# Attention scores as one fp32 product of q and k instead of three fp32r products of split parts

**Trace summary.** One profiled execution on the slowest core, in us unless ns is written; L12 is line 12 of the kernel. 1 busy time (PEld: TensorE's weight loads), 2 busy tenths in 40 slices (PEclk: granted clock), 3 DMA queues, 4 the chain that ended last, 5 costly groups with the idle time before them and its releaser, 6 DMA issues.

```text
span 594.7 us, 12503 instructions
## 1 busy us (share of the span) xinstructions
PE 563.5 (95%) x4384; PEld 470.7 (79%) x4384; DVE 389.9 (66%) x900; ACT 311.1 (52%) x980; POOL 294.2 (49%) x319
## 2 busy tenths in 40 slices
PE   8768589999999999999999999999999999999995
PEld 7757488888888788888887788888888788878763
DVE  4464877767668667777668767777668746644552
ACT  1412335763567535862567535863567537655661
POOL 3362276265635665264635665274635653532351
PEclk9966899999999999999999999999999999999998
DMA  6900000000000000001000000000000000000000
GB/s 237 420 17 1 7 4 1 2 7 13 2 1 2 28 0 0 0 0 26 0 0 0 26 0 0 0 0 26 0 0 0 18 1 1 2 11 1 1 10 9
DMA packets 5900, 13.00 MB, mean 22 GB/s; under 512 B 784, under 2 KB 4464, under 8 KB 5104
## 3 DMA queue, kind: packets, MB, share of 16 engines
q1 hardware_dynamic: 5872, 12.62, 5.8%
HBM read 11.57 MB, written 1.05 MB: 21 GB/s over the span
## 4 chain that ended last, share of the span: by engine, by line
PE 75%; POOL 10%; issue 6%; DVE 6%; ACT 2%; POOLq 0%; DVEq 0%; ACTq 0%
PE qk_ps L1129 9%; PE s_ps L1155 8%; PE qk_ps L1130 8%; PE o_ps L1180 7%; PE t_ps L1168 7%; PE scr L1143 6%; POOL prob L470 6%; PE scr L1095 5%; PE scr L1189 5%; PE scr L1023 5%; PE scr L1055 4%; PE scr L1016 3%; PE scr L1083 2%; POOL chain L429 2%; PE o_ps L1263 2%
## 5 line engine op out<-in xcount | busy, mean ns | idle before, releaser
L470 POOL TENSOR_TENSOR prob<-prob,rden 128x512 f32<-128x512 f32 x128 | 136.4, 1087 | 129.5 <-DVE rden L871 129.5
L599 ACT ACTIVATE prob<-s_ps,nmax 128x256 f32<-128x256 f32 x256 | 119.4, 477 | 77.1 <-DVE nmax L863 77.1
L863 DVE TENSOR_REDUCE nmax<-s_ps 128x2 f32<-128x512 f32 x128 | 82.4, 686 | 43.9 <-PE s_ps L1155 43.9
L1129 PE MATMUL qk_ps<-z_sb,wqk_sb 128*128 128x128 f32 x512 | 103.9, 285 | 0.3 <-DVE z_sb L850 0.3
L1130 PE MATMUL qk_ps<-u_sb,wqk_sb 128*128 128x128 f32 x512 | 99.8, 277 | 0.0
L1129 PEld LDWEIGHTS qk_ps<-z_sb,wqk_sb 128*128 128x128 f32 x512 | 78.5, 193 | 5.5 <-issue 0.6
L1130 PEld LDWEIGHTS qk_ps<-u_sb,wqk_sb 128*128 128x128 f32 x512 | 78.6, 194 | 0.0
L429 POOL TENSOR_TENSOR chain<-states,kr_sb 128x512 f32<-128x512 f32 x32 | 41.5, 1302 | 69.8 <-DVE states L778 69.8
L856 DVE SCALAR_TENSOR_TENSOR q_lo<-qk_ps,cst,q_hi 128x256 fp32r<-128x256 f32 x64 | 30.8, 481 | 67.1 <-ACT k_hi L592 67.0
L1168 PE MATMUL t_ps<-ident,prob 128*128 128x128 f32 x512 | 68.6, 274 | 3.2 <-POOL prob L470 3.2
L1180 PE MATMUL o_ps<-probT,v_sb 128*64 128x256 f32 x512 | 69.4, 392 | 0.0
(11 more groups left out here) (141 smaller groups left out, 1082.2 us busy)
## 6 DMA issues: line engine op xcount, KB each, us to landing
l0w_sb<-in_l0w SPq DMA_DIRECT2D x2, 1024.0 KB, 6.1
wqk_sb<-in_wqkv SPq DMA_DIRECT2D x1, 2048.0 KB, 11.1
wqk_sb<-in_winj SPq DMA_DIRECT2D x1, 2048.0 KB, 16.7
x_sb<-in_x SPq DMA_DIRECT2D x8, 128.0 KB, 2.2
u_in<-in_ctx_in SPq DMA_DIRECT2D x8, 128.0 KB, 2.2
prob<-in_wqkv SPq DMA_DIRECT2D x1, 1024.0 KB, 19.0
probT<-in_winj SPq DMA_DIRECT2D x1, 1024.0 KB, 21.0
out_z<-o_sb SPq DMA_DIRECT2D x8, 128.0 KB, 1.7
```

Source lines behind the costliest of these rows:

```text
L470: pool.tensor_tensor(x, x, r, ALU.mult).then_inc(norm_s, 1)
L599: last = act.activation(prob[:, par, h, it, :], s_ps[h][:, it, :], ACT.Exp, bias=nmax[:, par, h, it:it + 1], accum_out=prob_sum[:, par, h, ...
L863: dve.tensor_reduce(nmax[:, p % 2, h, :], s_ps[h][:, :, :], AX.X, ALU.max, negate=True).then_inc(max_s, 1)
L1129: pe.matmul(dst, wqk_sb[:, 0, lt, o], z_sb[:, lt * P:(lt + 1) * P], start=True, stop=False)
```

**Old kernel.**

- median of 3 runs: 595.93 us (594.73 to 598.01)
- profiled execution: its own time / its span: 596.38 us / 594.7 us
- PE busy: 563.5 us (95%)
- DVE busy: 389.9 us (66%)
- ACT busy: 311.1 us (52%)
- POOL busy: 294.2 us (49%)
- mean granted TensorE clock: 0.971

**Reference program.**

```python
h = einsum('od,bdl->bol', Wqkv_i, z1ss_i) + einsum('od,bdl->bol', Winj_i, u1ss_i)   # i: two halves of the 256 columns
q, k, v = split(h, 3, axis=1)            # 16 heads of 64, 256 positions each
rq = q + r_w_bias
score = einsum('bndi,bndj->bnij', rq, k) * 64 ** -0.5
prob = softmax(score, axis=-1)
attn_vec = einsum('bnij,bndj->bndi', prob, v)
# output projection, residual, layer norm
```

**Modification.** The two tiles q_sb and k_sb in fp32 take the place of the four split tiles. ACT evicts q and k into them; DVE's two subtractions and their slots in its order are gone; PE makes one fp32 product per head and half of the queries, on the 64 partitions of that head. The split of the weights of v keeps its engines, but its parts get names of their own in the order of `pro1`, the second low part now after `vr3` instead of after `vr1`. The short dummy matmuls are keyed by section: four that had stood under `red`, which `pro0` does not contain, are now made ahead of `red` in `pro1`.

```diff
-        q_hi = sb("q_hi", [P, 2, E], F32R)
-        q_lo = sb("q_lo", [P, 2, E], F32R)
-        k_hi = sb("k_hi", [P, 2, E], F32R)
-        k_lo = sb("k_lo", [P, 2, E], F32R)
+        q_sb = sb("q_sb", [P, 2, E])
+        k_sb = sb("k_sb", [P, 2, E])
...
-                act.activation(q_hi[:, par, :], qk_ps[:, 0, :], ACT.Identity, bias=col("q_bias", p))
-                act.activation(k_hi[:, par, :], qk_ps[:, 1, :], ACT.Copy, scale=SCALE).then_inc(qk_hi_s, 1)
+                act.activation(q_sb[:, par, :], qk_ps[:, 0, :], ACT.Identity, bias=col("q_bias", p))
+                act.activation(k_sb[:, par, :], qk_ps[:, 1, :], ACT.Copy, scale=SCALE).then_inc(qk_s, 1)
...
-            def qk_out(g, p):
-
-                par = p % 2
-                dve.wait_ge(qk_hi_s, NP * g + p + 1)
-                dve.scalar_tensor_tensor(q_lo[:, par, :], qk_ps[:, 0, :], col("q_bias", p), q_hi[:, par, :], ALU.add,
-                                         ALU.subtract)
-                dve.scalar_tensor_tensor(k_lo[:, par, :], qk_ps[:, 1, :], SCALE, k_hi[:, par, :], ALU.mult,
-                                         ALU.subtract).then_inc(qk_s, 1)
...
-                if name in ("xT", "vr1"):
-                    n = ("xT", "vr1").index(name)
+                if name in ("lo0", "lo1"):
+                    n = int(name[2])
                     dve.wait_ge(wv_hi_s, n + 1)
                     dve.tensor_tensor(wv_lo[:, n, :, :], wv_in[n], wv_hi[:, n, :, :], ALU.subtract).then_inc(wv_lo_s, 1)
...
                 for it in range(ET):
-                    for i, (q, k) in enumerate(((q_hi, k_hi), (q_hi, k_lo), (q_lo, k_hi))):
-                        for h in range(2):
-                            rows = slice(h * DH, (h + 1) * DH)
-                            last = pe.matmul(s_ps[h][:, it, :], q[rows, p % 2, it * P:(it + 1) * P], k[rows, p % 2, :],
-                                             start=(i == 0), stop=(i == 2))
-                            if it == ET - 1 and i == 2:
-                                last.then_inc(score_s, 1)
+                    for h in range(2):
+                        rows = slice(h * DH, (h + 1) * DH)
+                        last = pe.matmul(s_ps[h][:, it, :], q_sb[rows, p % 2, it * P:(it + 1) * P], k_sb[rows, p % 2, :],
+                                         start=True, stop=True)
+                        if it == ET - 1:
+                            last.then_inc(score_s, 1)
...
+            def fill(section, name):
+
+                for _ in range(FILL.get((section, name), 0)):
+                    pe.matmul(o_ps[:, 0:P], ident[:, :], ident[:, :], start=True, stop=True)
```

More of the change, by code:

```diff
@@ L63 @@
 LATE = ["Y'", "YT'", "yst'", "yn'", "OT'"]
-NO_SCRATCH = ["yst'", "yn'", "split", "ln1", "xhat", "scan0", "scan1", "scan2", "scan3", "hrstd", "xhat2", "takex"]
+NO_SCRATCH = ["yst'", "yn'", "split", "ln1", "xhat", "scan0", "scan1", "scan2", "scan3", "hrstd", "xhat2", "takex",
+              "hi0", "hi1", "lo0", "lo1"]
 SCHEDULE = {(0, 'start'): ['ln1', 'xhat', 'split', 'red'], (0, 'a'): ['xT'], (0, 'b'): ["Y'"], (0, 'c'): ['V00', 'mixin'], (1, 'a'): ['mix0', 'hrstd', 'mix1'], (1, 'b'): ['attT', 'V01'], (2, 'a'): ['wo', 'mix2'], (2, 'b'): ['xhat2'], (2, 'c'): ['dec1', "YT'"], (3, 'a'): ['dec2'], (3, 'b'): ['x2T'], (3, 'c'): ['kr', 'vg', 'V10'], (4, 'a'): ['vr0', 'scan0'], (4, 'b'): ['vr1'], (4, 'c'): ['vr2'], (5, 'a'): ['scan1', "yst'"], (5, 'b'): ["yn'"], (5, 'c'): ['V11'], (6, 'a'): ['scan2'], (7, 'a'): ['takex', 'kkrr', "OT'"], (7, 'b'): ['vr3'], (7, 'c'): ['scan3', 'ffn']}
@@ L69 @@
          for name in SCHEDULE.get((p, phase), [])]
-BEFORE = {'pro0': ['ln1', 'xhat', 'xT', 'takex', 'mixin', 'mix0', 'mix1', 'mix2', 'dec1', 'dec2', 'kr', 'vg', 'vr0', 'vr1', 'scan0', 'scan1', 'vr2', 'vr3', 'scan2', 'scan3'], 'pro1': ['ln1', 'red', 'xhat', 'xT', 'mixin', 'mix0', 'hrstd', 'mix1', 'attT', 'mix2', 'dec1', 'wo', 'dec2', 'kr', 'xhat2', 'x2T', 'vg', 'kkrr', 'vr0', 'scan0', 'vr1', 'scan1', 'ffn', 'vr2', 'takex', 'vr3', 'scan2', 'scan3']}
+BEFORE = {'pro0': ['ln1', 'xhat', 'xT', 'takex', 'mixin', 'mix0', 'mix1', 'mix2', 'dec1', 'dec2', 'kr', 'vg', 'vr0', 'vr1', 'scan0', 'scan1', 'vr2', 'vr3', 'scan2', 'scan3'], 'pro1': ['ln1', 'red', 'hi0', 'xhat', 'xT', 'lo0', 'mixin', 'mix0', 'hrstd', 'mix1', 'attT', 'mix2', 'dec1', 'wo', 'dec2', 'kr', 'xhat2', 'x2T', 'vg', 'kkrr', 'vr0', 'scan0', 'vr1', 'scan1', 'ffn', 'hi1', 'vr2', 'takex', 'vr3', 'lo1', 'scan2', 'scan3']}
 HOLDS = {
-    "pro0": FRONT, "pro1": FRONT + BACK, "first": FRONT + BACK + L1_STAGES,
+    "pro0": FRONT, "pro1": FRONT + BACK + ["hi0", "lo0", "hi1", "lo1"], "first": FRONT + BACK + L1_STAGES,
     "loop": FRONT + BACK + L1_STAGES + LATE, "pre": BACK + L1_STAGES + LATE, "last": L1_STAGES + LATE, "tail": LATE,
 }
-FILL = {'xT': 9, 'mixin': 10, 'mix0': 5, 'dec1': 4, 'dec2': 3, 'vr0': 4, 'vr1': 2, 'vr2': 3, 'red': 4}
-SLOTS = {'pe': ['scores', 'a', 'project', 'turn', 'b', 'attend', 'c'], 'act': ['exp0', 'a', 'qk', 'exp1', 'b', 'turned', 'attended', 'c'], 'dve': ['max0', 'max1', 'a', 'qk', 'b', 'sums', 'turned', 'c'], 'pool': ['a', 'b', 'norm', 'c'], 'pe0': ['attend6', 'turn', 'project', 'start', 'attend7'], 'act0': ['turned', 'attend6', 'qk', 'start', 'attend7'], 'dve0': ['turned', 'qk', 'start']}
+FILL = {('pro0', 'xT'): 9, ('pro0', 'mixin'): 10, ('pro0', 'mix0'): 5, ('pro0', 'dec1'): 4, ('pro0', 'dec2'): 3, ('pro0', 'vr0'): 4, ('pro0', 'vr1'): 2, ('pro0', 'vr2'): 3, ('pro1', 'red'): 4}
+SLOTS = {'pe': ['scores', 'a', 'project', 'turn', 'b', 'attend', 'c'], 'act': ['exp0', 'a', 'qk', 'exp1', 'b', 'turned', 'attended', 'c'], 'dve': ['max0', 'max1', 'a', 'b', 'sums', 'turned', 'c'], 'pool': ['a', 'b', 'norm', 'c'], 'pe0': ['attend6', 'turn', 'project', 'start', 'attend7'], 'act0': ['turned', 'attend6', 'qk', 'start', 'attend7'], 'dve0': ['turned', 'start']}
 SECTIONS = {
@@ L251, in rwkv_then_attention @@
         proj_s = sem("proj_s")
-        qk_hi_s = sem("qk_hi_s")
         qk_s = sem("qk_s")
@@ L675, in _ @@
                 stage("pro1", -1, name)
-                if name in ("red", "ffn"):
-                    n = ("red", "ffn").index(name)
+                if name in ("hi0", "hi1"):
+                    n = int(name[2])
                     act.wait_ge((in_wv0, in_wv1)[n], 16)
@@ L956, in step @@
                         turned(b - 1, NP - 1)
-                    if w == "qk":
-                        qk_out(b, 0)
                 for p in range(NP):
@@ L967, in step @@
                                 stage(section, b, name)
-                        if w == "qk" and p < NP - 1:
-                            qk_out(b, p + 1)
                         if w == "sums":
@@ L1260, in _ @@
             pe.wait_ge(setup, START_STEPS)
+            def fill(section, name):
+                for _ in range(FILL.get((section, name), 0)):
+                    pe.matmul(o_ps[:, 0:P], ident[:, :], ident[:, :], start=True, stop=True)
             for name in BEFORE["pro0"]:
-                for _ in range(FILL.get(name, 0)):
-                    pe.matmul(o_ps[:, 0:P], ident[:, :], ident[:, :], start=True, stop=True)
+                fill("pro0", name)
                 if name == "mixin":
@@ L1269, in _ @@
             for name in BEFORE["pro1"]:
+                fill("pro1", name)
                 if name == "red":
```

**Forecast.** The prediction took PE as the bound where the change acts. It summed 595.9 + 7.0 (scores) - 3 (DVE's relief) + 0.5 (dummy matmuls and later low part) to about 600.5 us, range 590 to 610 us.

**Effect.** The kernel now needs 1.8% more time.

The kernel takes 606.51 us (median of 4 runs, 604.99 to 607.79) against 595.41 us before: a ratio of 1.0177 with a 95% interval of 1.0133 to 1.0222, or 11.1 us more. The profiled execution took 607.79 us, its span is 606.1 us.

A forecast was written before the change was run, and what follows sets the result against it.

The forecast's parts named there:

- What bounds the kernel: Where the change acts, PE is the bound, busy 59.77 of 60 us between 300 and 360 us; only the last stretch leaves it idle.
- The size of the new product: Each pair's scores, priced like the attention product, go from 0.90 to 1.01 us on PE; 64 pairs add 7.0 us.
- Whether row halves overlap: In the scores, the two heads' fp32 products on different row halves overlap, as the attention product's column halves do.
- the slow case: In the scores, fp32 row halves do not overlap at all: 64 x 0.84 us, about 647 us; chance one in twelve.
- DVE's relief: DVE's lost work per pair, mostly worthless, saves 3 us through waits at the last batch's start and small waits elsewhere.
- the extra dummy matmuls and the later low part of the weights of v: Four dummy matmuls ahead of `red` and the later low part of the v weights cost 0.5 us, an estimate.

**Why the prediction was right in direction and bound, and where its sum was off.**

**The main cause, shown.** The change makes TensorE's share of the work longer, and TensorE is the bound. A pair's scores hold it for 1.06 us as one fp32 product per head and half, against 0.90 us as three fp32r products; 64 pairs make 10.2 of the 11.1 us. From the first scores of one batch of eight pairs to those of the next it took 67.12 us before and 68.37 us after, at a granted clock of 1.00. With three fp32r products put back in the changed kernel, all made of the rounded q and k, it took 595.36 us, the time of before, and 67.12 us for a batch; with the fp32 product alone put in the kernel before, DVE's (VectorE's) subtractions kept, it took 606.91 us, the time of the changed one, and 68.37 us for a batch.

**What bounds the kernel: right.** The prediction took TensorE as the bound since it was busy 59.77 of 60 us. After the change it is again, while VectorE's busy time fell from 389.9 to 341.4 us. One reading beside it was wrong: the prediction said that only the last stretch leaves TensorE idle. In the kernel before it was also idle for 13.2 of the first 60 us:

```profile
0.00:60.00 60.00, 46.81 (x268) 41.70 (x269) 29.91 (x72) 13.35 (x28) 23.78 (x39) 0.80 0.43 167
```

That did not move the sum, since the scores are not made there.

**The size of the new product: the mis-sized step.** The prediction took the price of four fp32 products in row halves from the attention product, four of the same size in column halves, 1.01 us, and got 64 x 0.11 = 7.0 us. It measured 1.06 us and 10.2 us. The price falls into parts that the rows show. Four products of 256 columns on the full array take 2 x 0.87 us; in two halves side by side that would be 0.87 us, and the way into the row halves adds 0.19 us. That second part is the difference between the scores made over the full array (1.73 us) and those with both heads on one half (1.92 us). 0.87 + 0.19 = 1.06 us, as measured. If the old scores pay the same 0.19 us, 0.71 us is left, six turns of 0.118 us (a turn is one fp32r product on each row half), and their starts in the kernel before are 0.11 to 0.12 us apart:

```profile
161.68 0.28 PE L1155 MATMUL s_ps<-k_hi,q_lo 64*128 64x256 f32 x2
161.80 0.28 PE L1155 MATMUL s_ps<-k_hi,q_hi 64*128 64x256 f32 x2
161.91 0.28 PE L1155 MATMUL s_ps<-k_lo,q_hi 64*128 64x256 f32 x2
```

The full array agrees: six fp32r products of 512 columns hold it for 1.39 us, 0.116 us for 256 columns, where a fp32 product of 256 columns takes 0.435 us. So the change trades 0.71 for 0.87 us of streaming, as the matmuls' time without the way in is called here. The attention product's 1.01 us holds 0.14 us beyond the streaming, and that difference of 0.05 us, 64 times, is the 3.2 us missed. The Trainium skill, FP8 and Floating Point Precision, TensorE Precision Notes, says that true FP32 makes four passes through the array. By that rule the change replaces three passes with four, and the trace agrees in size: each row half then makes 8 passes for a pair, 0.87 / 8 = 0.109 us each, and made 6 before, 0.71 / 6 = 0.118 us each. The Trainium skill, TensorEngine Tiling (Array Packing), Key Properties, says that changing the tiling mode drains the TensorE; the 0.19 us in and 0.20 us out agree.

**Whether row halves overlap: right.** The prediction gave the case that they do not one chance in twelve, at about 647 us. With both heads forced onto one half, so that nothing can overlap, the scores took 1.92 us and the kernel 657.06 us: had the halves not overlapped, the slow case would have been real, and somewhat slower than was said, as 1.74 us for four products in a row leaves out the way into the row half.

**What DVE's relief brings: too much was expected.** The prediction gave it 3 us, and 0.5 us to the extra dummy matmuls and the later low part of the weights of v. With the relief and those moves but three fp32r products, the kernel stood at 0.9982 of before (0.9958 to 1.0006): all of it together gains 1 us as the likeliest, 2.5 us at most. At the start of the last batch, where 0.82 us of VectorE's work stood on the chain of waits, only 0.67 us was gained, since an attention product of 1.01 us that had run under the wait took its place. In the full batches that follow the first it gains nothing: a batch takes 67.12 us with three fp32r products and 68.37 us with the fp32 product, each time with the subtractions and without them. There first-layer matmuls of 3.75 us stand between the projection and the attention product, and the subtractions are done by the end of them. The dummy matmuls and the moved low part were not run by themselves. In the kernel before with only the new product, which has neither, the first scores started at 79.0 us, in the changed kernel at 78.9 us, both at a granted clock of 0.86 over the first 60 us, so nothing shows that they matter.

**The sum.** 595.4 + 10.2 - 1.1 = 604.5 us, by the chain for the product and by the run with three fp32r products put back for the rest; the kernel measured 606.5 us. The 2 us left are within the spread of single executions (2.8 us between the four of the changed kernel, 3.3 us between the four of before), and the interval of the ratio leaves 7.9 to 13.2 us for the whole difference, where 9.1 is explained. Part of them may be the clock: in the profiled executions 12 matmul instructions of the last output projection took 2.79 us before and 3.90 us after, at a granted clock of 1.00 in the one stretch and 0.66 in the other, so for a part of it at 1.2 GHz, the lower of the two levels. The attention product ahead of it took 1.54 us against 1.01, so the dip is worth 1.6 us in all. The stretches of the changed kernel in which it falls, and behind them those of the kernel before at the same place:

```profile
585.00:590.00 5.00, 3.43 (x26) 1.96 (x22) 2.37 (x5) 2.69 (x10) 3.09 (x4) 1.00 0.08 26
590.00:595.00 5.00, 4.66 (x20) 3.07 (x20) 0.69 (x1) 0.98 (x2) 0.29 (x1) 0.66 0.00 0
...
575.00:580.00 5.00, 3.54 (x32) 2.24 (x28) 2.55 (x6) 2.85 (x11) 3.25 (x4) 1.00 0.10 30
580.00:585.00 5.00, 4.66 (x28) 3.16 (x27) 0.69 (x1) 0.98 (x2) 0.50 (x1) 1.00 0.00 0
```

TensorE was busy for 3.43 of the 5 us ahead of the fall, while it waited for the last pair's maxima, exponentials and division; it was busy for 3.54 of 5 us in the kernel before, and there nothing fell. The longer product does not bring the dip by itself. With both products of head 0 made ahead of those of head 1 the scores hold TensorE as long (1.07 us), and the same 12 instructions took 2.79 us in the profiled execution; in the kernel before with only the new product they took 3.76 us. What brings it stays open. Of the 6.0 us between the forecast of 600.5 us and the measured time, then, 3.2 us are the product, 1.4 us the relief (a net 2.5 us expected, 1.1 us found) and 2 us unexplained, less 0.5 us by which the kernel before was faster than the forecast started from.

**What to carry to other kernels.**

On an engine that is full, price a change of number format in passes times columns, and only then look at the work that it saves elsewhere: here one fp32 product held TensorE longer than three fp32r products (1.06 against 0.90 us for a pair), even with 4 of 12 matmul calls left, and 48.5 us taken off an engine with slack bought about 1 us. When you take a neighbour's price, split it first into streaming and the change of array shape, since that second part differs from place to place. Before you book a wait on the chain as a gain, look what else runs under it: that work is what the chain will show next.

**What the runs showed of the hardware that was not expected.**

- The order of products for the two row halves does not matter within a group of eight instructions. h0 h1 h0 h1, h1 h0 h0 h1 and h0 h0 h1 h1 all hold TensorE for 1.06 to 1.07 us, though on one half alone the eight take 1.92 us. In the last order the four instructions of one half come first. Half of the 1.73 us of eight is 0.87 us for them, an estimate, and with the 0.19 us of the way in that is already the whole 1.06 us, so those of the other half must have run beside them and not behind. How TensorE does that, the records do not show.
- Shifting the array between its full form and row halves costs 0.19 us one way and 0.20 us the other. Where a product on a part of the columns stands ahead (the attention product with its 64, or one with 32), the full-array scores, too, took 1.92 us: most likely they paid that product's way out.
- The mean granted clock of the first 60 us differed from execution to execution, and the first scores started later where it was lower: 0.80 and 80.2 us in the kernel before, 0.86 and 78.9 us in the changed one, 0.86 and 79.0 us in the kernel before with only the new product, 0.91 and 76.4 us in the changed one with three fp32r products put back. The stretch lines of the last of these show TensorE at the full level from 115 to 540 us:

```profile
0.00:60.00 60.00, 45.60 (x293) 40.06 (x294) 32.11 (x76) 15.37 (x34) 23.55 (x39) 0.91 0.43 167
...
115.00:540.00 425.00, 423.59 (x3402) 353.31 (x3402) 252.47 (x575) 241.28 (x776) 226.06 (x235) 1.00 0.02 6
```
